# The adapters' way up with 128 contraction rows in both of its matmuls, in a gated cross-attention block

## The edit

Both matmuls of the way up take rows 0 to 127 of `uT`, `lb_hi` and `lb_lo`. The three tiles and `lb_raw` get 128 partitions; rows 112 to 127 of `uT` and of `lb_raw` are zero. Rows 49 to 63 of `lb_lo` come out of the subtraction as zero and rows 64 to 127 are set to zero by a new VectorE instruction.

```diff
-        self.lb_raw = home("lb_raw", [STACK, EMBED], F32, 28 * KB)
+        self.lb_raw = home("lb_raw", [P, EMBED], F32, 28 * KB)
...
-        self.lb_hi, self.lb_lo = (home(f"lb_{t}", [STACK, EMBED], F32R, (24 + 4 * i) * KB) for i, t in enumerate(("hi", "lo")))
+        self.lb_hi, self.lb_lo = (home(f"lb_{t}", [P, EMBED], F32R, (24 + 4 * i) * KB) for i, t in enumerate(("hi", "lo")))
...
-        self.uT = sb("uT", [STACK, P], F32R)
+        self.uT = sb("uT", [P, P], F32R)
...
         if b.at(0):
-            pe.wait_ge(g.lb_lo, 1)
+            pe.wait_ge(g.lb_lo, 2)
         need(pe, g.u_lo, b.n + 1)
         cols = slice(h * HALF, (h + 1) * HALF)
         nc.tensor.matmul(m.f_ps[h][:, :], m.uT[:, :], m.lb_hi[:, cols], start=False, stop=False)
-        nc.tensor.matmul(m.f_ps[h][:, :], m.uT[0:LR + 1, :], m.lb_lo[0:LR + 1, cols], start=False,
+        nc.tensor.matmul(m.f_ps[h][:, :], m.uT[:, :], m.lb_lo[:, cols], start=False,
                          stop=True).then_inc(g.f_done, 1)
...
-        nc.vector.tensor_scalar(m.uT[LO_ROW // 2:LO_ROW, :],
-                                m.row_f[LO_ROW // 2:LO_ROW, 0:1].broadcast_to([LO_ROW // 2, P]), float(LR), None,
-                                ALU.is_equal).then_inc(g.ones_set, 1)
+
+        for rows in (slice(LO_ROW // 2, LO_ROW), slice(3 * LO_ROW // 2, P)):
+            nc.vector.tensor_scalar(m.uT[rows, :], m.row_f[rows, 0:1].broadcast_to([LO_ROW // 2, P]), float(LR), None,
+                                    ALU.is_equal).then_inc(g.ones_set, 1)
...
-                    nc.vector.tensor_tensor(m.lb_lo[0:LR + 1, :], m.lb_raw[0:LR + 1, :], m.lb_hi[0:LR + 1, :],
+                    nc.vector.tensor_scalar(m.lb_lo[LO_ROW:P, :], m.lb_hi[LO_ROW:P, :], 0.0, None, ALU.mult).then_inc(g.lb_lo, 1)
+                    nc.vector.tensor_tensor(m.lb_lo[0:LO_ROW, :], m.lb_raw[0:LO_ROW, :], m.lb_hi[0:LO_ROW, :],
                                             ALU.subtract).then_inc(g.lb_lo, 1)
-                    dve.wait_ge(g.lb_lo, 1)
+                    dve.wait_ge(g.lb_lo, 2)
```

More of the change, by code:

```diff
@@ L1026, in adapter_masks @@
                                 ALU.is_equal).then_inc(g.mask_steps, 1)
-        nc.vector.tensor_scalar(m.uT[LO_ROW // 2:LO_ROW, :],
-                                m.row_f[LO_ROW // 2:LO_ROW, 0:1].broadcast_to([LO_ROW // 2, P]), float(LR), None,
-                                ALU.is_equal).then_inc(g.ones_set, 1)
+        for rows in (slice(LO_ROW // 2, LO_ROW), slice(3 * LO_ROW // 2, P)):
+            nc.vector.tensor_scalar(m.uT[rows, :], m.row_f[rows, 0:1].broadcast_to([LO_ROW // 2, P]), float(LR), None,
+                                    ALU.is_equal).then_inc(g.ones_set, 1)
         dve.wait_ge(g.mask_steps, steps + 1)
-        dve.wait_ge(g.ones_set, 1)
+        dve.wait_ge(g.ones_set, 2)
     def maxima(b, s):
```

## The computation

```python
y = jnp.einsum('bsd,od->bso', x, weight) + bias
A = lora_A[adapter_idx]            # (32, 16, 1024)
Bw = lora_B[adapter_idx]           # (32, 1024, 16)
lo = jnp.einsum('bsr,bor->bso', jnp.einsum('bsd,brd->bsr', x, A), Bw) * LORA_SCALE
return y + jnp.where(use_lora, lo, 0.0)
```

## Where the time went without the edit

| what | value |
| --- | --- |
| median time | 1724.64 us |
| profiled execution, its own time | 1722.75 us |
| its span | 1721.0 us |
| TensorE busy, whole span | 1684.4 us, 98% |
| granted TensorE clock, mean | 0.996; 1.00 from 1262 to 1716 us |
| 1262 to 1716 us: TensorE busy | 454.00 of 454.00 us |
| 1262 to 1716 us: VectorE, ScalarE, GpSimd busy | 199.10, 64.02, 16.50 us |
| `lb_lo` made by VectorE (L1102), once, at 1219.6 us | 1.521 us |
| `lb_raw` set to zero by GpSimd (L1299), once | 0.953 us |
| `lb_hi` made by ScalarE (L850), once | 1.087 us |

### One profiled run, no edit

The page is one execution under the profiler, slowest core; times in us unless marked ns, Lnnn a source line. Parts: engine busy times, 40 slices in busy tenths (PEclk is TensorE's granted clock), DMA queues, the critical chain, the costliest instruction groups (busy, mean ns, idle before and its releaser), DMA issues.

```text
span 1721.0 us, 33874 instructions
## 1 busy us (share of the span) xinstructions
PE 1684.4 (98%) x11140; PEld 1427.3 (83%) x11140; DVE 945.5 (55%) x1899; ACT 710.8 (41%) x2627; POOL 504.2 (29%) x408
## 2 busy tenths in 40 slices
PE   5999999999999999999999999999799999999999
PEld 5999999999999877777777777777577777777776
DVE  7554444444443566666666666666654444444442
ACT  4222222222222777777777777777611111111110
POOL 5131122112211555555555555555310000000000
PEclk9999999999999999999999999999999999999999
DMA  7755655566557865555566666556422222222110
GB/s 262 241 176 171 212 187 158 168 205 200 158 161 212 245 165 146 146 146 146 154 157 155 156 156 163 156 146 179 149 74 74 73 73 73 73 73 69 69 69 37
DMA packets 155493, 251.08 MB, mean 146 GB/s; under 512 B 18146, under 2 KB 106082, under 8 KB 155459
## 3 DMA queue, kind: packets, MB, share of 16 engines
q1 hardware_dynamic: 155458, 250.63, 49.8%
HBM read 170.86 MB, written 79.72 MB: 146 GB/s over the span
## 4 chain that ended last, share of the span: by engine, by line
PE 94%; DVE 3%; DMA 2%; ACT 1%; issue 0%; SPq 0%; POOL 0%; ACTq 0%; DVEq 0%
PE bank L585 30%; PE bank L644 21%; PE bank L707 21%; PE bank L609 7%; PE bank L598 6%; PE bank L625 4%; PE bank L678 2%; PE bank L691 2%; PE bank L714 2%; PE bank L713 1%; DMA queries<-q_ring_lo 1%; ACT probs L812 0%; DVE wide_lo L893 0%; DMA raw_x<-in_x_t 0%; DMA cT_raw<-in_ctx 0%
## 5 line engine op out<-in xcount | busy, mean ns | idle before, releaser
L812 ACT ACTIVATE probs<-bank,neg_max 128x128 f32<-128x128 f32 x1024 | 362.8, 366 | 189.2 <-DVE neg_max L1040 189.0
L1275 POOL TENSOR_TENSOR probs<-probs,inv_sum 128x512 f32<-128x512 f32 x256 | 266.7, 1042 | 353.4 <-DVE inv_sum L1046 353.4
L585 PE MATMUL bank<-xT_hi,wide_hi 128*128 128x256 f32 x1024 | 292.9, 286 | 8.0 <-DVE k_out_lo L933 3.6
L585 PE MATMUL bank<-xT_hi,wide_lo 128*128 128x256 f32 x1024 | 291.4, 285 | 0.0
L585 PE MATMUL bank<-xT_lo,wide_hi 128*128 128x256 f32 x1024 | 291.4, 285 | 0.0
L1037 DVE TENSOR_REDUCE row_max<-bank 128x4 f32<-128x512 f32 x256 | 175.8, 687 | 94.2 <-PE bank L598 94.2
L812 ACT ACTIVATION_READ_ACCUMULATOR probs<-bank,neg_max 128x1 f32 x1024 | 207.7, 203 | 0.0
L585 PEld LDWEIGHTS bank<-xT_hi,wide_hi 128*128 128x128 f32 x1024 | 198.3, 194 | 8.8 <-DVE k_out_lo L933 3.8
L585 PEld LDWEIGHTS bank<-xT_hi,wide_lo 128*128 128x128 f32 x1024 | 198.4, 194 | 0.0
L585 PEld LDWEIGHTS bank<-xT_lo,wide_hi 128*128 128x128 f32 x1024 | 198.2, 194 | 0.0
L789 ACT ACTIVATE q_ring_hi<-bank,bq_col 128x256 fp32r<-128x256 f32 x128 | 60.6, 475 | 332.8 <-PE bank L585 324.6
(11 more groups left out here) (128 smaller groups left out, 3609.7 us busy)
## 6 DMA issues: line engine op xcount, KB each, us to landing
q_stack<-queries SPq DMA_DIRECT2D x96, 512.0 KB, 6.9
cT_raw<-in_ctx SPq DMA_DIRECT2D x32, 512.0 KB, 6.5
x_nat<-in_x SPq DMA_DIRECT2D x32, 512.0 KB, 6.7
raw_x<-in_x_t SPq DMA_DIRECT2D x32, 512.0 KB, 6.9
queries<-q_ring_hi SPq DMA_DIRECT2D x64, 256.0 KB, 2.6
queries<-q_ring_lo SPq DMA_DIRECT2D x64, 256.0 KB, 2.6
raw_x<-in_x SPq DMA_DIRECT2D x32, 512.0 KB, 8.4
attended<-x_out SPq DMA_DIRECT2D x32, 512.0 KB, 7.9
```

The costliest lines, as they stand in the source:

```text
L585: mm = nc.tensor.matmul(out, weights, data, start=(r == 0), stop=(r == GROUP_MM - 1))
L812: ins = nc.scalar.activation(m.probs[s % 4][:, j, :], m.score_ps[s % 2][:, j * P:(j + 1) * P], ACT.Exp, bias=m.neg_max[:, s, j:j + 1], sca ...
L1275: nc.gpsimd.tensor_tensor(m.probs[s % 4][:, :, :], m.probs[s % 4][:, :, :], m.inv_sum[:, s, :].unsqueeze(2).broadcast_to([P, GROUPS, P]), ...
```

## Measured

Change in run time: -1.0%.

| what | before | after |
| --- | --- | --- |
| median time | 1724.54 us (4 runs) | 1706.17 us (4 runs) |
| all runs | 1722.74 to 1725.97 us | 1704.6 to 1708.32 us |
| ratio, 95% interval | | 0.9895 [0.9878, 0.9912] |
| profiled execution's own time, span | 1722.75, 1721.0 us | 1708.32, 1706.5 us |
| load of the second up matmul (L714), first to last start | 1261.2 to 1716.6: 455.4 us | 1264.8 to 1702.0: 437.2 us |

The kernel is 18.4 us faster. The last line of the table measures the feed-forward stage alone, over 63 steps from one half to the next: 455.4 - 437.2 = 18.2 us. So the whole measured gain has its counterpart in that stage.

The account below looks back on a forecast made before the run. The prediction took TensorE to bound the kernel where the change acts: 0.28 us less for each of 64 halves, 18 us in all, against at most 1 us for the added VectorE instruction, gave 1707 us, range 1702 to 1715 us.

Parts of the forecast that it names:

- TensorE bounds the stage, every gap counts: Feed-forward stage, 1262 to 1716 us: TensorE busy throughout, VectorE under half, so every gap between matmul starts counts fully.
- The row count decides whether a load is hidden: Second up matmul: 49 rows leave its load and the next exposed, idle 0.35 and 0.24 us; 128 rows should hide both.
- I expect the usual pace on both sides: Steps into and out of the second up matmul: 0.32 plus 0.42 becomes 0.23 plus 0.23 us, 18 us in all.
- a fallback that ends in 12 us: Transition to float32 transposes or small matmuls stays exposed: about 0.10 us left each time, 6 us of the gain lost.
- the evidence for a hidden float32 load: Attention's transposes follow a 128-row matmul of the same kind after 0.23 us, so their type isn't what exposes the load.
- The extra VectorE instruction, at most 1 us of it reaches the end: Last attention batch: one added instruction, of the class of the 1.52 us subtraction; VectorE slack leaves at most 1 us.
- The way to no gain: Up matmuls: exposed loads have another cause, nothing gained, setup shows, 1726 us; chances within 0.2% 0.05, slower 0.02.

## Looking back

### Why the prediction was right

The main cause: with 49 rows in the second of the two matmuls that add the adapters (the second up matmul, L714), its own weight load and the first load behind it could not run under the matmul ahead. With 128 rows its own load can everywhere, and the load behind it where the eight transposes follow. With that matmul cut to 64 of the padded rows and everything else as changed, the kernel took 1723.91 us against 1724.54 before and 1706.17 with the change, and idle times of 0.35 and 0.25 us ahead of the two loads were back.

The prediction was 1707 us in a range of 1702 to 1715; 1706.17 us was measured. Its points:

- **TensorE bounds the stage, every gap counts.** Right. The steps of the chain lost 0.57 us a batch, 18.2 us in all; the starts of the second matmul's load spread over 18.2 us less, and the time fell by 18.4 us.
- **The row count decides whether a load is hidden.** Right, in the form that matters: with the second matmul at 49 or 64 rows between matmuls with more the kernel takes 1724.54 or 1723.91 us, with 112 rows in both up matmuls 1707.78 us, with 128 in both 1706.17. And with the 49-row matmul run twice in a row the second one added 0.24 us a half, the usual pace. So it is the change between row counts that costs, not the short matmul.
- **"I expect the usual pace on both sides", 0.28 us for each of the 64 halves.** Right in sum, wrong in its parts, and the sum came so close by luck, two misses that cancel. In the half that ends in the transposes both steps between starts came down as said, 0.32 + 0.42 to 0.23 + 0.23, which is 0.28 us; the transposes and the 24 matmuls behind them took another 0.09 us less, so the chain lost 0.37 us. In the half that ends in the eight small matmuls of the way down the step to them came down only to 0.31 us, because their load, with 48 columns, is still exposed (0.35 us idle ahead of it after the change): the chain lost 0.20 us. Together 0.57 us a batch, where 2 x 0.28 = 0.56 was forecast. The prediction priced a load that stays exposed, about 0.10 us each time, only as a fallback that ends in 12 us; it held for one of the two, with 0.08 us (0.31 instead of 0.23). That the two differ was readable before: the evidence for a hidden float32 load was taken from transposes with 128 columns and stretched to matmuls with 48, while the attention stage of the kernel before had matmuls with few columns behind full ones, and their first load is exposed (26.9 us of such idle time in 63 places):

```profile
1101.95 0.19 PEld L625 LDWEIGHTS bank<-probsT,values 128*32 128x32 f32 x8 [0.42 <-issue]
```

- **The extra VectorE instruction, at most 1 us of it reaches the end.** Right. It took 0.88 us, and the subtraction behind it 1.22 us instead of 1.52. In the four kernels that have the instruction TensorE waits 0.94 to 0.96 us for `probs` right after it, in the two that don't 0.22 and 0.24 us: 0.7 us more at that place. Nothing took it back: from that wait's end to the first transposes of the feed-forward stage the kernel before and the one with 64 rows in the second matmul both take 26.6 us. So the changed kernel gains 18.2 us in the one stage and pays 0.7 us ahead of it, which the medians, 18.4 us apart with an interval of 15 to 21 us, don't resolve.
- **The way to no gain (something other than the rows, as the same tile loaded twice).** Ruled out by the 64-row and the 112-row kernels, both of which load it twice.

The Trainium skill has a rule that fits on its page "TensorEngine Tiling (Array Packing)", Key Properties: a change of the tiling mode, and not merely of the tile, drains TensorE. With that rule the traces agree as far as modelled ends can show it: in the kernel with 64 rows in the second matmul each exposed load began 0.07 us before the modelled end of the matmul ahead.

One number needs care. The profiled spans differ by 14.5 us only, while the medians differ by 18.4. The missing 3.9 us lie ahead of the stage: its first transposes start at 1253.8 us in the profiled execution after and at 1249.9 us in the one before. Of that, 1.45 us were there before the new instruction ran, and no run here says from what; 0.7 us is the wait for `probs` above; and 1.7 us come behind it, where TensorE ran at half its clock from about 1242 to 1249 us (granted clock 0.50 from 1244 to 1248 us, 1.00 in the kernel before). The clock fell in the same stretch in every other profiled kernel but the one before, also in the one with the 49-row matmul run twice, which has nothing of the change (0.86 from 1226 to 1250 us, against 0.79 after and 1.00 before). There the stretch from the wait for `probs` to the first transposes was under 0.1 us longer than before, since TensorE waits in much of it anyway. So the fall doesn't need the change; why it lasted into the busy stretch in this one execution stays open.

### What to carry to other kernels

Between matmuls that stream one behind the other, look at the idle time ahead of each weight load: where it is not zero and no semaphore ended it, compare the shapes of the two matmuls, and pad the short one with zeros to a row count that measured well (96, 112 and 128 did here, 49 and 64 didn't) if its neighbours are full. Here it gave back 0.37 us where both changes of shape went away and 0.20 us where one did, beside a matmul of 0.23 us. The padding cost TensorE nothing, since the matmul with its 512 columns held the chain for 0.23 us with 49 rows behind its like as with 112 and 128. Don't carry it to columns without a look: matmuls with few columns that alternate between the two column halves may be overlapping, and then padding them costs more than the hidden load gives back. Widening the eight small matmuls from 48 to 112 columns lost 0.57 us a batch, as much as the whole change had gained (1725.85 us).

### What the hardware showed beyond the expectation

- The small float32 matmuls in alternate column halves take 0.06 us a pass with 48 columns, in pairs that start together, and 0.11 us with 112, one by one. The expectation for 112 columns gave all of them 0.8 us, the time of eight passes where there are 16, and missed by 30 us (1696 expected, 1725.85 measured).
- The granted clock dropped inside the last batch of attention in five of the six profiled kernels, after TensorE had waited 2.49 or 2.50 us for `probsT`. The views by windows of the kernel after and, second, of the kernel before (start:end us, length, busy time of TensorE, its loads, VectorE, ScalarE, GpSimd, then granted clock, DMA share, GB/s):

```profile
1232.00:1236.00 4.00, 4.00 (x17) 3.17 (x16) 2.71 (x5) 1.91 (x10) 1.04 (x1) 0.60 0.16 29
```

```profile
1232.00:1236.00 4.00, 2.32 (x10) 1.36 (x10) 1.91 (x5) 3.43 (x11) 1.04 (x1) 1.00 0.84 249
```

The 0.60 is a mean of full clock and half of it, 2.4 and 1.2 GHz. The kernel before had the same wait of 2.49 us and kept the full clock all the same, so such a wait by itself doesn't settle whether the clock falls.
